# Two AFNO layers on one core: x and out relaid by tile and pixel row, one butterfly of two tiles moved into TensorE's sums

## The diff under test

x arrives laid out as tile, pixel within a part, row part, column part and channel, and the output leaves as batch, pixel, row part, column part and channel; the host only permutes. The loads go by tile in whole blocks (two halves for tiles 0 and 1, one transfer each for tiles 2 to 5), and the results go into two buffers `ob`, which lie over x tiles that have been used, and from there in one to three transfers per batch. In tiles 0 and 1 (F_LONG) VectorE stops after the butterfly `yb`; TensorE sums the products of the two halves of `yb` in PSUM, for one of the two classes of columns with a negated copy of the table, which ScalarE makes at the start. ORDER changes, and one warming product less is made.

```diff
-WARM = 4
+WARM = 3
+F_LONG = 2
-ORDER = [("LOAD", 2), ("DFT8", 0), ("LOAD", 3), ("FWD", 0), ("DFT8", 1), ("DFT8", 2), ("DFT8", 3), ("FWD", 1),
-         ("FWD", 2), ("MLP1A", 0), ("FWD", 3), ("DFT8", 4), ("MLP1B", 0), ("MLP1A", 1), ("FWD", 4), ("DFT8", 5),
-         ("MLP1B", 1), ("LOAD", 4), ("MLP1A", 2), ("FWD", 5), ("HERMITE", 0), ("HERMITE", 1), ("MLP1B", 2),
-         ("MLP2A", 0), ("HERMITE", 2), ("MLP1A", 3), ("MLP1B", 3), ("MLP2B", 0), ("MLP2A", 1), ("MLP2B", 1),
+ORDER = [("LOAD", 2), ("DFT8", 0), ("DFT8", 1), ("LOAD", 3), ("FWD", 0), ("FWD", 1), ("DFT8", 2), ("DFT8", 3),
+         ("FWD", 2), ("MLP1A", 0), ("DFT8", 4), ("FWD", 3), ("LOAD", 4), ("MLP1B", 0), ("MLP1A", 1), ("DFT8", 5),
+         ("FWD", 4), ("MLP1B", 1), ("MLP1A", 2), ("FWD", 5), ("HERMITE", 0), ("HERMITE", 1), ("MLP1B", 2),
+         ("MLP2A", 0), ("HERMITE", 2), ("MLP1A", 3), ("MLP2B", 0), ("MLP1B", 3), ("MLP2A", 1), ("MLP2B", 1),
...
             def load_x(b):
-                for i in range(HI):
-                    for j in range(WI):
-                        sp.dma_start(xs[:, i, j, b * C:(b + 1) * C], x_v[b, i, :, j]).then_inc(in_x[b], 16)
+            def load_x(t):
+                sp.dma_start(xs[t], x[t]).then_inc(in_x[t], 32)
...
             def store(b):
                 for i in range(HI):
-                    for j in range(WI):
-                        if b < B - 1 or i == 0 or j % 2 == 0:
-                            if j % 2 == 0:
-                                sp.wait_ge(out_ready, 2 * HI * b + 2 * i + j // 2 + 1)
-                            sp.dma_start(out_v[b, i, :, j], xs[:, i, j, b * C:(b + 1) * C]).then_inc(stored, 16)
+                    if b < B - 1 or i == 0:
+                        sp.wait_ge(out_ready, 2 * HI * b + 2 * i + 2)
+                        sp.dma_start(out[b, :, i], ob[b % 2][:, i]).then_inc(stored[b], 16)
+                    else:
+                        sp.wait_ge(out_ready, 2 * HI * b + 2 * i + 1)
+                        sp.dma_start(out[b, :, i, 0:2], ob[b % 2][:, i, 0:2]).then_inc(stored[b], 16)
...
-            for b in range(2):
-                for j in range(WI):
-                    sp.dma_start(xs[:, 0, j, b * C:(b + 1) * C], x_v[b, 0, :, j]).then_inc(in_x[b], 16)
-                if b == 0:
-                    sp.dma_start(k_fwde[:], c_fwde.rearrange("n p f -> p n f")).then_inc(in_kf[0], 16)
+            sp.dma_start(xs[0][:, 0], x[0, :, 0]).then_inc(in_x[0], 16)
+            sp.dma_start(k_fwde[:], c_fwde.rearrange("n p f -> p n f")).then_inc(in_kf[0], 16)
+            sp.dma_start(xs[1][:, 0], x[1, :, 0]).then_inc(in_x[1], 16)
...
-                    elif b < B:
-                        load_x(b)
+                    elif b == 3:
+                        load_x(3)
+                        load_x(4)
                     else:
+                        load_x(5)
...
+                    if t == 0 and i == 1:
+                        pe.wait_ge(fwdn_ready, 2)
                     for p in range(2):
-                        if i == 1:
+                        if i == 1 and t < F_LONG:
+                            to = o[:, p, 0:2 * EVEN].rearrange("q (r n) -> q r n", r=2)
+                            for k, (at, n) in enumerate(F_CLASSES[p]):
+                                table = k_fwde[:, p, 2 * at:2 * (at + n)]
+                                for j in range(2):
+                                    rhs = k_fwdn[:, p, :] if j == 1 and k == 1 else table
+                                    last = nc.tensor.matmul(to[:, :, at:at + n], yb[t % 2][:, p, j, :], rhs,
+                                                            start=j == 0, stop=j == 1)
+                        elif i == 1:
...
-                    for j in range(1, WI, 2):
-                        act.wait_ge(out_ready, 2 * HI * b + 2 + j // 2 + 1)
-                        act.dma_start(out_v[b, 1, :, j], xs[:, 1, j, b * C:(b + 1) * C]).then_inc(stored, 16)
+                    act.wait_ge(out_ready, 2 * HI * B)
+                    act.dma_start(out[b, :, 1, 2:4], ob[b % 2][:, 1, 2:4]).then_inc(stored[b], 16)
...
+            act.dma_start(xs[0][:, 1], x[0, :, 1]).then_inc(in_x[0], 16)
+            act.dma_start(k_fwdo[:], c_fwdo.rearrange("n p f -> p n f")).then_inc(in_kf[1], 16)
+            act.dma_start(xs[1][:, 1], x[1, :, 1]).then_inc(in_x[1], 16)
+            act.dma_start(xs[2], x[2]).then_inc(in_x[2], 32)
...
+            act.wait_ge(in_kf[0], 16)
+            for p in range(2):
+                at, n = F_CLASSES[p][1]
+                nc.scalar.activation(k_fwdn[:, p, :], k_fwde[:, p, 2 * at:2 * (at + n)], ACT.Copy,
+                                     scale=-1.0).then_inc(fwdn_ready, 1)
...
             def dft8(t):
-                for b in batches(t):
-                    dve.wait_ge(in_x[b], 16 * HI * WI)
+                dve.wait_ge(in_x[t], 32)
...
+                z = yb[t % 2]
+                if t < F_LONG:
+                    nc.vector.tensor_tensor(z[:], ya[:, :, 0:2], ya[:, :, 2:4], ALU.add).then_inc(y_even, 1)
+                    return
```

More of the change, by code:

```diff
@@ L72 @@
 NX = 4
-WARM = 4
+WARM = 3
 F_TILES = B * C // P
+F_LONG = 2
 F_EVEN = 2 * EVEN
-def batches(t):
-    return range(t * P // C, ((t + 1) * P - 1) // C + 1)
 def pieces(t):
@@ L106, in afno2 @@
         k_fwde = sb("k_fwde", [P, 2, F_EVEN])
+        k_fwdn = sb("k_fwdn", [P, 2, 2 * TWOS])
         k_fwdo = sb("k_fwdo", [P, 4, 2 * ODD])
@@ L115, in afno2 @@
         wt = sb("wt", [ONE + 1, 4, SLOTS, ONE + 1])
-        xs = sb("xs", [P, HI, WI, B * C])
+        x_all = sb("x_all", [P, F_TILES * HI * WI * P])
+        n = HI * WI * P
+        xs = [x_all[:, n * t:n * (t + 1)].rearrange("p (i j c) -> p i j c", i=HI, j=WI) for t in range(F_TILES)]
+        n = HI * WI * C
+        ob = [x_all[:, n * i:n * (i + 1)].rearrange("p (i j c) -> p i j c", i=HI, j=WI) for i in range(2)]
         ya = sb("ya", [P, 2, WI, P])
-        yb = sb("yb", [P, 2, 2, P])
+        yb = [sb(f"yb{i}", [P, 2, 2, P]) for i in range(2)]
         ye = [sb(f"ye{i}", [P, 2, 2, P]) for i in range(2)]
@@ L149, in afno2 @@
         in_sign = sem("in_sign")
-        in_x = [sem(f"in_x{b}") for b in range(B)]
+        in_x = [sem(f"in_x{t}") for t in range(F_TILES)]
         zero_done = sem("zero_done")
@@ L156, in afno2 @@
         y_even = sem("y_even")
+        fwdn_ready = sem("fwdn_ready")
         y_odd = sem("y_odd")
@@ L191, in afno2 @@
         out_ready = sem("out_ready")
-        stored = sem("stored")
+        stored = [sem(f"stored{b}") for b in range(B)]
         steps = [(st, b, i) for st, b in ORDER if st in STEPS for i in range(STEPS[st])]
@@ L214, in afno2 @@
         block = ctx.enter_context(nc.Block())
-        x_v = x.rearrange("b (i h j w) c -> b i h j w c", i=HI, h=HP, j=WI)
-        out_v = out.rearrange("b (i h j w) c -> b i h j w c", i=HI, h=HP, j=WI)
         @block.sync
         def _(sp):
-            def load_x(b):
-                for i in range(HI):
-                    for j in range(WI):
-                        sp.dma_start(xs[:, i, j, b * C:(b + 1) * C], x_v[b, i, :, j]).then_inc(in_x[b], 16)
+            def load_x(t):
+                sp.dma_start(xs[t], x[t]).then_inc(in_x[t], 32)
             def x_slots(t):
@@ L266, in _ @@
                     store(b)
-            sp.wait_ge(stored, 16 * HI * WI * B)
+            for b in range(B):
+                sp.wait_ge(stored[b], 16 * (2 if b < B - 1 else 3))
         @block.tensor
@@ L529, in dft8 @@
                     dve.wait_ge(fwd_mm, STEPS["FWD"] * (t - 1))
-                xx = xs[:, :, :, t * P:(t + 1) * P]
+                xx = xs[t]
                 nc.vector.tensor_tensor(ya[:, 0], xx[:, 0], xx[:, 1], ALU.add)
                 nc.vector.tensor_tensor(ya[:, 1], xx[:, 0], xx[:, 1], ALU.subtract).then_inc(y_own, 1)
-                dve.wait_ge(y_own, 2 * t + 1)
+                dve.wait_ge(y_own, t + 1 + max(0, t - F_LONG))
                 nc.vector.tensor_tensor(yo[t % 2][:], ya[:, :, 0:2], ya[:, :, 2:4], ALU.subtract).then_inc(y_odd, 1)
[L535 to L538, removed]
+                z = yb[t % 2]
+                if t < F_LONG:
+                    nc.vector.tensor_tensor(z[:], ya[:, :, 0:2], ya[:, :, 2:4], ALU.add).then_inc(y_even, 1)
+                    return
+                nc.vector.tensor_tensor(z[:], ya[:, :, 0:2], ya[:, :, 2:4], ALU.add).then_inc(y_own, 1)
+                dve.wait_ge(y_own, t + 2 + t - F_LONG)
+                nc.vector.tensor_tensor(ye[t % 2][:, :, 0], z[:, :, 0], z[:, :, 1], ALU.add)
+                nc.vector.tensor_tensor(ye[t % 2][:, :, 1], z[:, :, 0], z[:, :, 1], ALU.subtract).then_inc(y_even, 1)
             def mlp1a(b):
@@ L639, in invo @@
                 dve.wait_ge(es_ready, b + 1)
+                if b >= 2:
+                    dve.wait_ge(stored[b - 2], 32)
                 for i in range(HI):
-                    r = xs[:, i, :, b * C:(b + 1) * C]
+                    r = ob[b % 2][:, i]
```

(11 more changed lines are left out.)

## The program it belongs to

```python
xk = jnp.fft.rfft2(x, axes=(1, 2), norm='ortho')          # 32 x 17 positions per channel
xr, xi = real and imaginary part, channels in 8 blocks of 24
o1r = relu(xr @ w1[0] - xi @ w1[1] + b1[0])
o1i = relu(xi @ w1[0] + xr @ w1[1] + b1[1])
o2r = o1r @ w2[0] - o1i @ w2[1] + b2[0]
o2i = o1i @ w2[0] + o1r @ w2[1] + b2[1]
xc = softshrink(o2r, 0.01) + 1j * softshrink(o2i, 0.01)
out = jnp.fft.irfft2(xc, s=(32, 32), axes=(1, 2), norm='ortho') + x
```

## Baseline

| what | value |
|---|---|
| median of two runs | 121.7 us |
| the profiled execution's own time | 121.82 us |
| its span in the profile | 120.0 us |
| TensorE matmul, busy | 103.7 us (86%) |
| VectorE, busy | 93.3 us (78%) |
| ScalarE, busy | 65.5 us (55%) |
| GpSimd, busy | 61.3 us (51%) |
| stores `out<-xs` | 32 of 96 KB, median 2.2 us from issue to landing |
| loads `xs<-x` | 32 of 96 KB, median 6.2 and 6.4 us |
| DMA packets | 12989, of which 11185 under 2 KB |

### Its profile

How to read it: one execution, slowest core, us unless ns; L and a number is a source line. 1 busy time by engine, 2 the same in 40 slices (tenths; PEclk the granted TensorE clock), 3 DMA queues, 4 the chain that set the end, 5 groups by cost and what they waited for, 6 DMA issues and landing times.

```text
span 120.0 us, 2023 instructions
## 1 busy us (share of the span) xinstructions
PE 103.7 (86%) x648; PEld 87.0 (73%) x648; DVE 93.3 (78%) x178; ACT 65.5 (55%) x110; POOL 61.3 (51%) x50
## 2 busy tenths in 40 slices
PE   5921997899999999999899999999999999999300
PEld 2401786679978978977599797896899989899200
DVE  1074299999998998998999889879891969699940
ACT  0000444274785784866779788798797382912000
POOL 8970079992097098069019999908879000000000
PEclk9999599999999999999999999999999999999955
DMA  2899999853340176170000000000000024553574
GB/s 54 224 264 290 272 271 273 221 131 85 62 124 0 21 192 232 54 180 0 0 0 0 3 0 5 0 0 0 0 8 0 0 66 124 144 146 95 154 192 139
DMA packets 12989, 12.08 MB, mean 101 GB/s; under 512 B 1713, under 2 KB 11185, under 8 KB 12978
## 3 DMA queue, kind: packets, MB, share of 16 engines
q1 hardware_dynamic: 9858, 9.66, 30.8%
q10 hardware_dynamic: 3120, 2.29, 7.2%
HBM read 5.46 MB, written 3.15 MB: 72 GB/s over the span
## 4 chain that ended last, share of the span: by engine, by line
PE 54%; DVE 8%; issue 7%; POOL 5%; ACT 3%; DVEq 0%; POOLq 0%; ACTq 0%
PE ps L299 17%; PE ps L318 15%; PE ps L394 7%; POOL xm L691 5%; PE ps L349 5%; PE ps L381 4%; PE ps L293 3%; PE ps L289 3%; DVE xs L642 2%; DVE xs L643 1%; DVE od L637 1%; ACT zl L477 1%; PE ps L384 1%; DVE xm L597 1%; ACT zs L480 1%
## 5 line engine op out<-in xcount | busy, mean ns | idle before, releaser
L299 PE MATMUL ps<-xm,wt 97*97 97x272 f32 x128 | 30.6, 393 | 0.4 <-DVE y L612 0.3
L691 POOL TENSOR_TENSOR xm<-y,xm 96x544 f32<-96x544 f32 x16 | 21.0, 1343 | 18.9 <-DVE y L570 13.8
L299 PEld LDWEIGHTS ps<-xm,wt 97*97 97x97 f32 x128 | 20.5, 164 | 8.3 <-issue 0.8
L699 POOL TENSOR_TENSOR xm<-y,xm 96x544 f32<-96x544 f32 x16 | 21.0, 1346 | 4.3 <-DVE y L612 4.3
L293 PE MATMUL ps<-k_fwdo,yo 128*128 128x256 f32 x48 | 13.3, 426 | 5.7 <-DMA k_fwdo<-c_fwdo 4.8
L293 PEld LDWEIGHTS ps<-k_fwdo,yo 128*128 128x128 f32 x48 | 10.0, 213 | 8.6 <-DMA k_fwdo<-c_fwdo 5.7
L423 ACT ACTIVATE xp<-ps 128x512 f32<-128x512 f32 (+1 forms) x12 | 7.5, 624 | 11.4 <-PE ps L293 8.4
L557 DVE SCALAR_TENSOR_TENSOR o2l<-ps,o2h 97x544 fp32r<-97x544 f32 x16 | 11.6, 723 | 2.1 <-ACT o2h L452 1.9
L443 ACT ACTIVATE up<-ps,k_lam 96x544 f32<-96x544 f32 x16 | 11.1, 711 | 3.0 <-PE ps L318 1.5
L612 DVE SCALAR_TENSOR_TENSOR y<-ps,up 96x544 f32<-96x544 f32 x16 | 11.4, 720 | 1.6 <-ACT up L462 0.9
L433 ACT ACTIVATE oh<-ps 97x544 fp32r<-97x544 f32 x16 | 10.0, 622 | 4.1 <-PE ps L299 4.1
(11 more groups left out here) (53 smaller groups left out, 191.9 us busy)
## 6 DMA issues: line engine op xcount, KB each, us to landing
out<-xs SPq DMA_DIRECT2D x30, 96.0 KB, 2.2
xm<-xp SPq DMA_DIRECT2D x12, 204.0 KB, 3.4
xs<-x ACTq DMA_DIRECT2D x16, 96.0 KB, 6.4
xs<-x SPq DMA_DIRECT2D x16, 96.0 KB, 6.2
wt<-w_slots SPq DMA_DIRECT2D x4, 145.5 KB, 7.8
xm<-xp SPq DMA_DIRECT2D x4, 136.0 KB, 2.8
k_fwdo<-c_fwdo ACTq DMA_DIRECT2D x1, 512.0 KB, 8.2
k_invo<-c_invo SPq DMA_DIRECT2D x1, 512.0 KB, 4.5
```

What stands on the lines that cost most here:

```text
L299: last = nc.tensor.matmul(o[0:m, k, 0:HALF], lhsT, rhs[:, k * HALF:(k + 1) * HALF], start=True, stop=True)
L691: nc.gpsimd.tensor_tensor(xx, y0[s][:], xx, ALU.add).then_inc(x1_p, 1)
L699: nc.gpsimd.tensor_tensor(zz, y1[s][:], zz, ALU.add).then_inc(z_p, 1)
```

## On the chip

New time over old: 0.942, so faster.

The kernel after takes 114.89 us (median of 11 runs, 114.67 to 115.21), beside 121.92 us (10 runs) for the kernel before on the same chips. The ratio is 0.942, with a 95% interval of 0.939 to 0.945. The span of the profiled execution fell from 120.0 to 112.9 us.

The account below looks back on a forecast made before the run. The prediction took the loads to bound the start and a hardly resting TensorE the rest from the first MLP1A product. Its sum was 121.7 - 3.1 (start) - 1.8 (end) = 116.8 us, range 115.0 to 119.0 us.

Parts of the forecast that it names:

- What bounds the kernel: Whole kernel: loads decide the start, TensorE hardly rests from the first MLP1A product, and bringing it forward shortens the kernel equally.
- The gain of the start: Start: k_fwdo near 8.5 us, DFT8 of tile 1 near 11.5, first MLP1A product near 20.4, 3.1 us earlier.
- the smaller x: Loads of tiles 0 and 1: 1.0 MB instead of 1.5 MB, saving 1.9 us at 272 GB/s.
- about one more: Loads ahead of k_fwdo: one transfer where there were four, the shorter issuing giving about one us more.
- The end: After VectorE's last result: one issue of about 0.7 us and 2.1 us of landing, so 1.8 us go.
- The reason given, the number of transfers: End of SyncE's queue: with one to three transfers per batch the queue has no arrears.
- The sums on TensorE: TensorE, tiles 0 and 1: doubled even products cost 1.15 us per tile, partly in gaps; FWD 1 skips the last butterfly.
- The clock and the rival: Start: first FWD product at clock 0.50; rival with doubled products at that clock, 122.5 us; slower by over 2%: 0.02.
- The slower ending: First MLP1A product waits for tile 1's regrouping behind early loads of tiles 3 and 4; with the 0.50 clock, 122.5 us.
- The range: Whole kernel: 115.0 to 119.0 us around the predicted 116.8 us; chance of faster by over 2% 0.88.

## Afterwards

### Why the direction was right and the time was missed

**The main cause.** The kernel is faster because the loads up to the x of tile 1 are issued in 1.5 us instead of 6.5, bring 0.5 MB less and move faster. The table of the odd products, k_fwdo, is there at 7.62 us instead of 11.64 and the x of tile 1 at 8.96 instead of 14.24, and the first MLP1A product follows at 17.85 instead of 23.54; 5.7 of the 7.1 us of the span are won there. The new order of the stages and the warming product left out had no part in that: with the butterflies back on VectorE the first MLP1A product came 9.26 us after the x of tile 1, and in the kernel before 9.30. Three edits of the new kernel show that three things count. With rows of 512 B in place of long contiguous runs, tile 1 came 0.7 us later, and tile 2 late enough that the first MLP1A product came 2.0 us later. Four times as many issues on top of that, with the same bytes and runs, delayed tile 1 by another 2.1 us. With the 0.5 MB of tile 2 loaded ahead of it in the new kernel, tile 1 came 2.4 us later. That the three make up 5.2 of the 5.28 us is partly luck. The issues and the extra bytes put in at once delayed tile 1 by 6.9 us, and the runs of the kernel before are 768 B long, not 512. From the kernel with short rows and four times the issues to the kernel before 2.5 us are left (11.75 to 14.24), which hold the larger x, the longer issue of each transfer (0.65 to 0.72 us against 0.46 to 0.51) and the other runs, and no run divides them.

**What bounds the kernel: right, as far as the traces show.** The prediction said that the loads set the start, by k_fwdo for TensorE and by tile 1 for VectorE, that TensorE hardly rests from the first MLP1A product on, and that what is won ahead of it is won in full. From that product to VectorE's last instruction both kernels take 91.8 us. The other kernels take 92.0 to 93.3 us for it, so the middle is not fixed to better than about 1.5 us. In the kernel before, the way to that product ran over tile 1: TensorE waited 1.2 us for VectorE's results between k_fwdo and that product, and VectorE worked without a pause from tile 1 on. In the kernel after it runs over k_fwdo: TensorE works without a pause from there, 10.23 us, and tile 1 has a slack of 0.33 us. With the stores alone put back to 96 KB, k_fwdo came at 7.52 us and that product at 17.75, again 10.23 us later.

**The gain of the start: the step that failed.** The prediction priced the smaller x as 0.5 MB at the old 272 GB/s, 1.9 us, and gave "about one more" for the shorter issuing, so that tile 1 would come at 11.5 us. It came at 8.96. The error of 2.54 us went through unchanged: 17.85 instead of 20.4 at the first MLP1A product. The term most under-sized is the issuing: four times the issues cost 2.1 us at tile 1, not one. The length of the runs had no term and cost 0.7 us, and 0.5 MB more ahead of tile 1 cost 2.4 us instead of 1.9. Behind this stands the rate. The prediction took the DMA for full at 272 GB/s in the kernel before. From 3 to 6 us its share was 0.82 and it moved 224 GB/s, while each queue was still issuing transfers of 96 KB at 0.65 to 0.72 us each; from 6 to 9 us, at a share of 1.00, it moved 264. The kernel after moves 381 and 350 GB/s in the same stretches, the latter at a share of 1.03. From 2 us to the arrival of tile 1 the mean is 349 GB/s after and 254 before. A time at which the DMA is busy was read as a time at which it runs at its best rate.

**The end: right in kind, 0.4 us too large.** Predicted were 1.8 us, measured are 1.44. The queue has no arrears now, as was said, but the span ends 3.2 us behind VectorE, not 2.8: the last issue took 0.35 us instead of 0.7, and the last store, of 192 KB, needed 2.8 us behind its issue instead of 2.1. The reason given, the number of transfers, is the smaller part: with 32 stores of 96 KB in the new layout the end was only 0.34 us later.

**The sums on TensorE: no gain lost, but not for the reason given.** The prediction put the extra products at 1.15 us for each of two tiles and let most of that fall into gaps. They cost about 1.0 us each (the even products of a tile fill 1.98 us instead of 0.99), and there are no gaps left: TensorE does not pause between k_fwdo and the first MLP1A product. They took the place of waits. With the butterflies back on VectorE, TensorE waited 1.4 us for it in that stretch, which took 10.46 us instead of 10.23.

**The clock and the rival.** The first group of FWD products was at a granted clock of 0.50 and took 3.65 us, after 4.85 us without work for TensorE; it now takes 1.99 at full clock, after 0.67 us. In the kernel before the slow clock cost next to nothing: the next product stood 0.23 us waiting for VectorE's result of tile 1 anyway. In the kernel after it would count, as TensorE has no pause behind it. With tile 2 loaded ahead the clock fell again and the group took 3.63 us, and TensorE's work from there to the first MLP1A product filled 12.30 us instead of 10.23. In that run VectorE's result of tile 1 was late by as much, so it does not tell what the clock alone costs. The slower ending, with tile 1's regrouping held up behind tiles 3 and 4, did not come about; TensorE never waited for it.

**The range.** 114.89 us lies just below its lower end of 115.0. The gain of the start was 2.6 us larger than its term and that of the end 0.4 us smaller, and the range had no room for a rate of the loads other than that of before.

### What to carry to other kernels

Where a kernel starts by waiting for loads, read three things for each transfer ahead of the wait: when its issue ends, how many bytes stand ahead of it on both queues, and how long its contiguous runs are. Do so for every input that the start needs, here k_fwdo as well as the x of tile 1, since the one that is not in the way now may be next. A busy DMA in the old trace is not a rate to forecast with when transfer size and layout change; look at the windows in which the issues are still going on. Put what the first dependent work needs at the head of the queues in few large transfers, and nothing ahead of it.

### What the runs showed of the hardware

The time to issue one transfer was not the same for equal sizes: 96 KB took 0.60 us of SyncE's queue where a partition's row was found by two strides (row and column of the picture) and 0.44 us where one stride did; the landing fell from 2.2 to 1.8 us as well. I had not expected it, and the two strides are only the likeliest reason, as the layout changed in other ways too.

The loads of the kernel after moved 381 GB/s from 3 to 6 us and 349 GB/s from 2 to 8.96 us; in two other kernels with the same loads it was 351 and 365 GB/s from 3 to 6 us. The Trainium skill, "DMA: Bandwidth & Descriptors", section "Where 436 GB/s comes from", puts the limit of HBM for one core at about 358 GB/s and that of the fabric at 435; the mean agrees with the first, while 381 GB/s lies above it. So for one core running alone, as here, the first is no limit over 3 us, and the measurement decides.

Runs of 512 B instead of 2 to 4 KB cost 12% of the rate from 6 to 9 us (307 GB/s against 350); from 3 to 6 us no cost is clear (358 against 351 to 381). The Trainium skill, "DMA: Bandwidth & Descriptors", section "Why small descriptors are slow (HBM only)", names a fixed cost per packet that weighs more the shorter the packet is; the direction agrees with these rows, which can't tell that cost from others.

VectorE's additions of `ye`, 256 elements a partition, took 0.42 us at most places and 1.04 and 1.15 us at some of the start, the long ones all beside work of GpSimd. The Trainium skill, "SBUF — State Buffer", section "SBUF: two separate sides", tells of one pair of ports that either VectorE or GpSimd holds for a whole instruction, also when VectorE has two inputs in SBUF and GpSimd reads SBUF. The long ones fit this, though others of 0.41 us stood beside GpSimd's work too; no run here took GpSimd's work away, so it is not shown.
